# First stage of a gated cross-attention layer: the order in which context is loaded, turned and split for the first unit of key products

**Profiler page.** One profiled execution on the slowest core, in us unless ns is written; L12 is line 12 of the kernel. 1 busy time (PEld: TensorE's weight loads), 2 busy tenths in 40 slices (PEclk: granted clock), 3 DMA queues, 4 the chain that ended last, 5 costly groups with the idle time before them and its releaser, 6 DMA issues. The chain is left out here.

```text
span 886.5 us, 17912 instructions
## 1 busy us (share of the span) xinstructions
PE 858.2 (97%) x5008; PEld 760.9 (86%) x5008; DVE 617.3 (70%) x1308; ACT 468.7 (53%) x1291; POOL 656.9 (74%) x610
## 2 busy tenths in 40 slices
PE   5999999997999999999999999999999999999797
PEld 4788888886989898998989898989899898989675
DVE  6787777664776857676757667586767685768464
ACT  5333443345746556564647474655646464746652
POOL 5787788758878778687877787876868686876770
PEclk9999999998999999999999999999999999999899
DMA  8668667465755637464646565474646465652502
GB/s 237 157 178 202 157 157 198 130 169 108 151 97 125 121 110 136 103 134 100 133 103 130 109 136 104 115 132 111 124 107 135 96 135 105 134 131 53 153 13 84
DMA packets 436621, 113.26 MB, mean 128 GB/s; under 512 B 407152, under 2 KB 411248, under 8 KB 436592
## 3 DMA queue, kind: packets, MB, share of 16 engines
q1 hardware_dynamic: 436592, 112.90, 56.5%
HBM read 77.20 MB, written 35.65 MB: 127 GB/s over the span
## 5 line engine op out<-in xcount | busy, mean ns | idle before, releaser
L1034 PE MATMUL bank<-wvT,ctxT 128*128 128x256 f32 x1536 | 186.9, 283 | 0.0
L1034 PEld LDWEIGHTS bank<-wvT,ctxT 128*128 128x128 f32 x1536 | 185.5, 192 | 0.0
L1034 PE MATMUL bank<-xT,wqT 128*128 128x512 f32 x768 | 180.9, 391 | 0.0
L1034 PEld LDWEIGHTS bank<-xT,wqT 128*128 128x128 f32 x768 | 143.9, 189 | 29.5 <-POOL wqT L608 0.2
L1034 PE MATMUL bank<-woT,attnT 128*128 128x512 f32 x720 | 168.1, 392 | 0.0
L1034 PEld LDWEIGHTS bank<-woT,attnT 128*128 128x128 f32 x720 | 135.5, 190 | 27.5
L826 ACT ACTIVATE scores_area<-scores_area,neg_max 128x128 f32<-128x128 f32 x256 | 99.8, 391 | 47.0 <-DVE neg_max L1301 42.8
L1328 DVE STREAM_TRANSPOSE rows<-scores_area 128x512 f32<-128x512 f32 x64 | 43.4, 696 | 88.9 <-POOL scores_area L603 82.5
L660 POOL TENSOR_TENSOR kT<-kept_area,kT 128x512 fp32r<-128x512 f32 x64 | 81.7, 1302 | 21.9 <-ACT kT L859 21.9
L1135 PE MATMUL bank<-tT,kw 128*128 128x512 f32 x384 | 92.0, 392 | 0.6 <-DVE tT L1350 0.6
L594 POOL TENSOR_TENSOR scores_area<-mask_add,pos 128x1024 f32<-128x1024 bf16 x32 | 69.7, 2179 | 25.3 <-DVE scores_area L1292 22.6
(11 more groups left out here) (113 smaller groups left out, 1663.7 us busy)
## 6 DMA issues: line engine op xcount, KB each, us to landing
keys<-staged SPq DMA_DIRECT2D x64, 256.0 KB, 3.1
kept_area<-keys SPq DMA_DIRECT2D x32, 512.0 KB, 4.0
blocked_probs<-rows SPq DMA_DIRECT2D x64, 256.0 KB, 2.0
pT_f<-blocked_probs SPq DMA_DIRECT2D x256, 64.0 KB, 2.7
raw<-in_L_xattn_w_k SPq DMA_DIRECT2D x64, 128.0 KB, 3.3
raw<-in_L_xattn_w_q SPq DMA_DIRECT2D x64, 128.0 KB, 3.2
raw<-in_L_xattn_w_v SPq DMA_DIRECT2D x64, 128.0 KB, 3.1
raw<-in_L_xattn_w_out SPq DMA_DIRECT2D x128, 64.0 KB, 2.5
```

The lines of the kernel that those rows point to most:

```text
L1034: last = nc.tensor.matmul(bank, stationary[s], moving[t], start=(m == 0), stop=(m == n - 1))
```

**Starting point.**

- time, median of 3 runs: 890.04 us (888.4 to 893.64)
- the profiled execution's own time: 888.33 us
- its span: 886.5 us
- mean granted TensorE clock: 0.992
- busy: PE, DVE, POOL, ACT: 858.2 us (97%), 617.3 us (70%), 656.9 us (74%), 468.7 us (53%)

**Computes.**

```python
def _L0_xattn_ref(hidden_states, key_value_states, attention_mask, position_bias, ln_weight, w_q, w_k, w_v, w_out):
    x = _rmsnorm(hidden_states, ln_weight)                 # x: (8, 128, 512)
    h_q = (x @ w_q.T).reshape(b, lq, H, DH)                # H = 32, DH = 128
    h_k = (key_value_states @ w_k.T).reshape(b, lk, H, DH) # context: (8, 128, 512)
    h_v = (key_value_states @ w_v.T).reshape(b, lk, H, DH)
    score = jnp.einsum('bqhd,bkhd->bhqk', h_q, h_k) + position_bias[None]
    score = softmax(where(mask, score, -inf)); score = where(mask, score, 0)
    attn = jnp.einsum('bhqk,bkhd->bqhd', score, h_v).reshape(b, lq, H * DH)
    return hidden_states + attn @ w_out.T
x = x + tanh(g_xattn[0]) * _L0_xattn_ref(_layernorm(x), ctx, mask, ...)
x = x + tanh(g_ffn[0]) * _L0_ffn_ref(_layernorm(x), ...)
```

**Change tried.** The context tiles 0 to 3 are loaded first, then the first key weights, then the tiles 4 to 7. The turns come in the order CT 0 to 3, TT with n = 0, TT with n = 1, CT 4 to 7, and those from the seventh on stand between the products of unit 0, in the banks 6 and 7 by turns. `t_rows` are made in two halves (the pair for n = 0, the pair for n = 1); VectorE makes those of b = 0, 1 and 2, GpSimd those of b = 3. VectorE's and ScalarE's work is put in the same order, with the adds of unit 0 between the splits, and the turning of the second unit's key weights (`turn_key_weights(1)`) behind CT 5.

```diff
-    TURNS = []
-    for b in range(HB):
-        TURNS += [("CT", b), ("CT", b + HB)]
-        if b >= 1:
-            TURNS += [("TT", b - 1, 0), ("TT", b - 1, 1)]
-    TURNS += [("TT", HB - 1, 0), ("TT", HB - 1, 1)]
+    TURNS = ([("CT", b) for b in range(HB)] + [("TT", b, n) for n in range(2) for b in range(HB)]
+             + [("CT", b) for b in range(HB, B)])
...
         def turn_bank(turn):
             n = turn_index[turn]
-            return banks[n % BANKS if n < CONTEXT_TURNS else 6 + n % 2]
+            return banks[n if n < BANKS else 6 + n % 2]
...
-            load_ctx(0)
-            load_ctx(HB)
+            for b in range(HB):
+                load_ctx(b)
             load_k(0)
-            for b in range(1, HB):
+            for b in range(HB, B):
                 load_ctx(b)
-                load_ctx(b + HB)
             sp.wait_ge(kw_turned, 2)
             load_k(1)
...  GpSimd (in t_rows_of, on VectorE too, the four steps become two pairs)
-            t_rows_of(1)
-            t_rows_of(2)
-            for name in ("S1", "S2", "S3", "S4"):
-                sum_key_weights(name, 0)
-            for group in ("A1", "S21", "S3"):
-                key_weights_lo(group, 0)
+            sum_key_weights("S1", 0)
+            sum_key_weights("S2", 0)
+            key_weights_lo("A1", 0)
+            t_rows_of(3, 0)
+            key_weights_lo("S21", 0)
+            sum_key_weights("S3", 0)
+            sum_key_weights("S4", 0)
+            t_rows_of(3, 1)
+            key_weights_lo("S3", 0)
...  ScalarE
             for turn in TURNS[:CONTEXT_TURNS]:
+                if turn == ("TT", 0, 0):
+                    key_weights_hi("A1", 0)
                 if turn == ("TT", 2, 0):
-                    key_weights_hi("A1", 0)
+                    key_weights_hi("S21", 0)
+                if turn == ("TT", 0, 1):
+                    copy_p1(0)
+                if turn == ("TT", 2, 1):
+                    key_weights_hi("S3", 0)
+                if turn == ("CT", HB):
+                    key_weights_hi("A22S4", 0)
                 turn_hi(turn)
-            for group in ("S21", "S3", "A22S4"):
-                key_weights_hi(group, 0)
...  TensorE, in turn()
                 if n >= BANKS:
-                    pe.wait_ge(turned_split, n - BANKS + 1 if n < CONTEXT_TURNS else max(n - 1, CONTEXT_TURNS))
+                    pe.wait_ge(turned_split, n - 1)
...
-            for step in TURNS[:CONTEXT_TURNS]:
-                turn(step)
-            pe.wait_ge(turned_split, CONTEXT_IN)
+            TURNS_BEFORE = {1: TURNS[0:6], 2: TURNS[6:8], 6: TURNS[8:10], 5: TURNS[10:12], 7: TURNS[12:14],
+                            4: TURNS[14:16]}
+            TURNED_FOR = {1: ("CT", HB - 1), 6: ("TT", HB - 1, 0), 7: ("TT", HB - 1, 1), 3: ("CT", B - 1)}
             for u in range(UNITS):
                 for product in PRODUCTS:
-                    if u == 0 and product == 6:
-                        pe.wait_ge(turned_split, CONTEXT_TURNS)
+                    if u == 0:
+                        for step in TURNS_BEFORE.get(product, []):
+                            turn(step)
+                        if product in TURNED_FOR:
+                            pe.wait_ge(turned_split, turn_index[TURNED_FOR[product]] + 1)
                     multiply(product, u)
...  VectorE
-            t_rows_of(0)
-            turn_lo(("CT", 0))
-            turn_lo(("CT", HB))
+            for b in range(HB):
+                turn_lo(("CT", b))
             turn_key_weights(0)
-            turn_lo(("CT", 1))
-            turn_lo(("CT", HB + 1))
+            t_rows_of(0, 0)
+            t_rows_of(1, 0)
             turn_lo(("TT", 0, 0))
-            turn_lo(("TT", 0, 1))
-            t_rows_of(3)
-            for turn in TURNS[6:CONTEXT_TURNS]:
-                if turn == ("TT", 2, 0):
-                    turn_key_weights(1)
-                turn_lo(turn)
+            t_rows_of(2, 0)
+            turn_lo(("TT", 1, 0))
+            t_rows_of(0, 1)
+            turn_lo(("TT", 2, 0))
+            t_rows_of(1, 1)
+            turn_lo(("TT", 3, 0))
             dve.wait_ge(bounds_set, 2)
             for u in range(UNITS):
+                if u == 0:
+                    t_rows_of(2, 1)
+                    turn_lo(("TT", 0, 1))
+                    turn_lo(("TT", 1, 1))
                 add_to_block("C11", 2, u, p1, p1_copied)
+                if u == 0:
+                    turn_lo(("TT", 2, 1))
+                    turn_lo(("TT", 3, 1))
                 add_product(6, u, p1, p1_copied, u2, u2_made)
                 add_product(5, u, u2, u2_made, u4, u4_made)
+                if u == 0:
+                    turn_lo(("CT", HB))
+                    turn_lo(("CT", HB + 1))
+                    turn_key_weights(1)
                 add_product(7, u, u2, u2_made, u3, u3_made)
                 add_to_block("C22", 5, u, u3, u3_made)
+                if u == 0:
+                    turn_lo(("CT", HB + 2))
+                    turn_lo(("CT", HB + 3))
```

More of the change, by code:

```diff
@@ L106, in flamingo_layer @@
     turn_index = {turn: n for n, turn in enumerate(TURNS)}
-    CONTEXT_IN = turn_index[("CT", B - 1)] + 1
     def quarters(kind, s):
@@ L620, in transposed_probs_lo, with t_rows_of @@
                 nc.gpsimd.tensor_tensor(lo, whole, hi.bitcast(F32), ALU.subtract).then_inc(pT_ready, 1)
-            def t_rows_of(b):
+            def t_rows_of(b, pair):
                 near, far = ctx_tile[b], ctx_tile[b + HB]
@@ L627, in t_rows_of @@
                 half = D // 2
[L628 to L631, removed]
+                for at, one, other, made in (((1, far[:, 0:half], near[:, 0:half], 0),
+                                              (0, far[:, half:D], t_rows[:, b, 1, :], 1)),
+                                             ((2, far[:, half:D], far[:, 0:half], 0),
+                                              (3, near[:, half:D], t_rows[:, b, 0, :], 2)))[pair]:
                     if made:
@@ L861, in _ @@
             for turn in TURNS[:CONTEXT_TURNS]:
+                if turn == ("TT", 0, 0):
+                    key_weights_hi("A1", 0)
                 if turn == ("TT", 2, 0):
-                    key_weights_hi("A1", 0)
+                    key_weights_hi("S21", 0)
[5 more added lines that the diff above has]
+                    key_weights_hi("A22S4", 0)
                 turn_hi(turn)
-            for group in ("S21", "S3", "A22S4"):
-                key_weights_hi(group, 0)
             for u in range(UNITS):
-                copy_p1(u)
+                if u >= 1:
+                    copy_p1(u)
                 if u + 1 < UNITS:
@@ L1102, in turn @@
                 elif kind == "TT":
-                    pe.wait_ge(t_rows_made[b], 4)
+                    pe.wait_ge(t_rows_made[b], 2 * step[2] + 2)
                 else:
```

**After the run.** The edit hardly moved the run time (+0.48%).

The changed kernel takes 892.61 us (median of 13 runs, 890.6 to 895.06) where the kernel before takes 889.29 us (13 runs): a ratio of 1.0048, 95% interval 1.0035 to 1.0061, that is 3.1 to 5.4 us more (the two medians alone are 3.3 us apart). The profiled execution took 894.74 us, its span is 893.0 us.

A forecast was written before the change was run, and what follows sets the result against it. The prediction took unit 1's start as the bound, held by VectorE's queue: key weights at 9.0 us plus 21.9 us put product 3 at 30.9 and unit 1 at 32.3, 1.2 us later; 891 us, range 887 to 894.5.

The forecast's parts named there:

- the start of unit 1: TensorE, second unit: busy without a gap from there on, so the change is worth what it does to this start, before near 31.1 us.
- no change that matters: Whole kernel: 891 us, within 0.5% of the kernel before, chance 0.84; slower by over 0.5% 0.10, faster 0.06.
- forecast delay of unit 1: TensorE, second unit: starts at 32.3 us, 1.2 us later than before, because product 3 waits for the last context split.
- The step that failed: VectorE, key weights at about 9.0 us to last context split: turns, sums, splits and adds make 21.9 us; product 3 at 30.9.
- a sum took 0.80 and not 0.65 us: VectorE, twelve sums of context rows: 0.65 us each, 7.8 in all, between 0.38 with GpSimd idle and 0.9 with it working.
- the landing at 10.3 and not 9.0 us: First key weights: landed at 8.11 us before; two more context loads of 0.43 us ahead make it about 9.0 us.
- The other path: Second unit's key weights: turned by about 28.2 us, GpSimd's four sums of 0.78 us end at 31.3, a split behind them.
- the first products came 4.7 and not 7 us earlier: TensorE, unit 0: the change lets products 1 and 2 start some 7 us earlier.
- The slow case that it named: Unit 0: sums at 0.9 us join handshakes over banks 6 and 7; unit 1 near 36 us, 895 us; slower by over 0.5% 0.10.

**Why the prediction was right in kind and what it had wrong.**

**Main cause of the loss.** Behind the first unit TensorE runs without a gap before and after, so the loss is the later start of the second unit (unit 1): 35.6 us instead of 31.1, and the key stage ends 4.66 us later (182.40 against 177.74 us); the kernel became 3.1 to 5.4 us slower by the runs. Turns of the context that used to be done ahead of the products now stand between them, and the second unit's weights stand in VectorE's queue behind those turns. Three numbers, read from the traces, make it up:

- Moving turns behind the first products brought the first one, product 1, forward by 4.7 us, but the third one, product 6, which needs eight splits, only by 0.69 us (24.14 to 23.45 us).
- Before the change no turn was left at that point; after it six turns still stood among the remaining products. A product with its two turns took 2.26 us, one alone 1.36 us. With the two waits of the next point taken out, the stretch from product 6 to the stage end was still 3.19 us longer than before (156.79 against 153.60 us): 2.7 us are three pairs of turns at 0.90 us, the rest is mostly short waits.
- The second unit's key weights were queued on VectorE behind the split of a late turn, so they were turned at 29.98 instead of 20.43 us and their split was ready at 35.5 us; the adds of unit 0 held the last split of the context back to 33.85 us at the same time. With the weights turned some 5 us earlier and the adds behind the last split, this came back: 2.16 us in the trace, counted from product 6, and a ratio to the kernel before of 1.0014 (0.9998 to 1.0030) instead of 1.0048 (1.0035 to 1.0061). The weights alone gave 0.98 us (ratio 1.0023), the adds alone 0.32 us (1.0037).

-0.69 + 3.19 + 2.16 = 4.66 us. The third number is shown by a run that undoes its cause; the second is what remains after it, explained from the rows of the trace.

**What the prediction had right.** The loss was read from the start of unit 1, that start was forecast later in spite of the earlier first products, with the last split and the second unit's weights as the two things that could hold it; both did, within 0.3 us of each other (product 3 would have made room near 35.3 us, the weights were ready at 35.5). The range of 887 to 894.5 us around its 891 us held the measured 892.61 us. That is in part luck: the forecast loss was 1.2 us and the measured one 3.1 to 5.4 us, a range 7.5 us wide had room for both, and the change stayed within the 0.5% of "no change that matters" by a hair (ratio 1.0048, interval up to 1.0061).

**What it had wrong.** The forecast delay of unit 1 was 1.2 us, the measured one 4.5 us (35.6 against 31.1 us). The step that failed was to put the last split of the context at the landing of the key weights plus VectorE's own work, 21.9 us, as if VectorE's queue ran without waits and its order did not matter. The work itself came out near that, 22.07 us busy, but by two errors that cancel: a sum took 0.80 and not 0.65 us, 1.8 us over the twelve, and instructions on VectorE overlap by about as much in all (the one at 11.52 us started before the two from 10.29 us had run their 1.30 us). What was missing were the landing at 10.3 and not 9.0 us (four loads ahead of the weights took 1.81 us to issue, and theirs 4.56 us where it had been 3.78) and the waits of 1.5 us: together 2.8 of the 3.0 us by which product 3 started later than forecast (33.9 against 30.9 us). The second unit's weights, ready at 35.5 us, cost the last 0.3 us. The other path, which seemed to agree, went through the same queue: those weights were turned by 31.3 and not 28.2 us. And the first products came 4.7 and not 7 us earlier.

Correcting the terms would only have mended the number. With 2.1 us of sums taken off VectorE altogether, product 6 started at 23.46 and the stage ended at 182.40 us, both unchanged, and VectorE waited 1.24 us more for ScalarE at one split. With the sums of one block made ahead of the key weights it waited 2.72 us at one place. So shortening the queue of an engine that was 94% busy (22.07 of 23.56 us) did not by itself move the end; moving the second unit's weights forward in it did.

**The slow case that it named.** Its way to a clear loss was handshakes over two banks between TensorE, ScalarE and VectorE, with unit 1 near 36 us and 895 us in all. Unit 1 did start near 36 us, at 35.6, and by a chain through these three engines, but not because of the banks: with three and more banks for the late turns product 6 came 0.45 us earlier, the products from it on kept 2.27 us each, unit 1's weights were ready 0.43 us earlier, and the ratio stayed at 1.0039 (1.0023 to 1.0055). The chain is in the order of the queues: a turn stands behind a product on TensorE, the copy behind the turn on ScalarE, the split and everything behind it on VectorE.

**What stays open.** Why product 6 came only 0.69 us earlier is settled in part.

- The key weights landed 2.2 us later than before the change (10.29 against 8.11 us), behind two more context tiles, and in three kernels with the same work ahead of product 6 it started 13.15 or 13.16 us after they landed. But with only two tiles loaded ahead they landed at 8.46 us and product 6 still started at 23.96 us: VectorE then split the tiles 1 to 3 only from 10.81 to 13.50 us.
- Product 1 and the turns behind it ran at about half speed: six matmuls in 2.91 us, later ones in 1.63. The granted clock is recorded as 1.00 there. In the run that only moved the second unit's weights forward it is recorded as 0.50 ahead of a product 1 nearly as slow, 2.59 us, and as 1.00 from 17.43 us on; there product 6, with the same work ahead of it, came 12.51 us after the landing, 0.65 us sooner. The rows of that run (the granted clock is the third number from the end):

```profile
12.00:15.00 3.00, 1.85 (x9) 1.45 (x9) 2.97 (x4) 0.60 (x1) 2.92 (x4) 0.50 0.93 146
15.00:17.40 2.40, 2.40 (x8) 1.92 (x7) 2.33 (x4) 1.12 (x2) 1.52 (x2) 0.57 0.73 207
17.43:18.20 0.77, 0.77 (x9) 0.77 (x8) 0.77 (x2) 0.14 (x1) 0.77 (x2) 1.00 1.06 404
```

- Sums on VectorE took up to 1.51 us while GpSimd worked.

Keeping TensorE busy ahead of product 1, or the sums apart from GpSimd's work, wasn't tried.

**What to carry to other kernels.**

Work set among products is not free because its first consumers start earlier: count what still stands on the product engine when the last operand is ready, and look up what is queued behind the delayed splits on every other engine, above all the operands of the next unit. A busy share of 94% does not make an engine the limit; take work out of it and see whether the end moves or a wait grows. Where two operands arrive within 0.3 us of each other, bringing one forward shows only part of what it is worth (0.98 and 0.32 us alone, 2.16 us together), so bring both.

**What the runs showed of the hardware.**

A sum of two SBUF tiles on VectorE took 0.38 us at 11.52 us, with GpSimd idle at its start, and 1.51 us at 17.49 us beside a GpSimd split of 1.28 us. The Trainium skill, page "SBUF — State Buffer", section "Who interferes with whom", says that VectorE and GpSimd share a port pair, and that a two-input operation of VectorE from SBUF contends with GpSimd's reads; the trace agrees, since the splits, which read one input from PSUM, stayed at 0.69 us throughout.

TensorE lost its clock behind a gap: after 2.0 us with nothing to do ahead of product 3 in the kernel whose late turns used more banks, work began again at 33.47 us with the granted clock still at 1.00, and then it was 0.50 (1.2 instead of 2.4 GHz) throughout 35.1 to 38.0 us, and the two products of unit 1 that fell there put it a microsecond behind the changed kernel (its unit 1's product 3 at 44.86 against 43.87 us), although its unit 0 had been 0.4 us ahead. The Trainium skill, page "TensorE: Matmul & The Clock Gate", Part 1, gives these two levels, the lower one for an idle engine; the trace agrees on the levels, but here the fall came only after work had begun again.

With the same order of loads the first key weights landed at 9.4 to 10.6 us in the traces of seven kernels, a spread as large as some of the effects looked for here.
